# Modulation rows made in the first four units, one use of the transpose bank per unit, and another order of the loads

### Which function is being tuned?

```python
mod = (_silu(L0_c) @ L0_wmod).reshape(L0_c.shape[0], 6, 1, -1)
sa, ca, ga, sb, cb, gb = (mod[:, 0], mod[:, 1], mod[:, 2], mod[:, 3], mod[:, 4], mod[:, 5])
ga = (2 * (ga >= 0) - 1) * jnp.maximum(jnp.abs(ga), 0.25)
gb = (2 * (gb >= 0) - 1) * jnp.maximum(jnp.abs(gb), 0.25)
h = _layernorm(x, axis=-1) * (1 + ca) + sa
x = x + ga * _L0_attn_ref(h, L0_attn_Wk, L0_attn_Wv, L0_attn_Wo, L0_attn_gate, L0_attn_freqs)
h = _layernorm(x, axis=-1) * (1 + cb) + sb
x = x + gb * _L0_ffn_ref(h, L0_ffn_router_w, L0_ffn_gate_w, L0_ffn_up_w, L0_ffn_down_w)
```

### What does the change do?

Rows of the modulation: all nine steps in units 0 to 3, over the banks WO, WO + 1 and TP in turn; the operand `csb` moves into the buffer of `h2`. The transpose bank has one use in each of units 6 to 11: the product `fix` is made in two halves, in units 10 and 11. VectorE adds 1 to cb in unit 7 and finishes GB behind the blocks of the experts. SyncE issues the rows of x for group g + 2 right behind the store of group g - 1, and two experts' loads in each of groups 1 to 4.

```diff
--- before.py
+++ after.py
@@ -89,14 +89,12 @@
         xn2 = late[:, 14 * WIN:16 * WIN].rearrange("p (q d) -> p q d", q=Q)
         assert 16 * WIN <= LATE * KT * 2 * EH
 
-        MODE = 0
         EARLY = 8
         TW = WIN + 1
-        early = egu[:, MODE * KT * 2 * EH:(MODE + EARLY) * KT * 2 * EH]
-        assert MODE + EARLY == E - LATE and KT * 6 * D + KT * B * P + 7 * TW <= EARLY * KT * 2 * EH
+        early = egu[:, 0:EARLY * KT * 2 * EH]
+        assert EARLY == E - LATE == 8 and KT * 6 * D + 7 * TW <= EARLY * KT * 2 * EH
         wmod = early[:, 0:KT * 6 * D].rearrange("p (k n) -> p k n", k=KT)
-        csb = early[:, KT * 6 * D:KT * 6 * D + KT * B * P].rearrange("p (k b m) -> p k b m", k=KT, b=B)
-        ang = early[:, KT * 6 * D + KT * B * P:KT * 6 * D + KT * B * P + 7 * TW]
+        ang = early[:, KT * 6 * D:KT * 6 * D + 7 * TW]
         trow, whole = ang[:, 0:TW], ang[:, TW:3 * TW].rearrange("p (s t) -> p s t", s=2)
         angles = ang[:, 3 * TW:7 * TW].rearrange("p (k s t) -> p k s t", k=2, s=2)
 
@@ -136,6 +134,7 @@
         rows_flat = sb("xr_and_h2", [P, 2, Q, D])
         xr = rows_flat[:, 0, :, :]
         h2 = rows_flat[:, 1, :, :]
+        csb = h2.rearrange("p q d -> p (q d)").rearrange("p (k b m) -> p k b m", k=KT, b=B)
         xgT_flat = sb("xgT", [P, KT * WIN])
         h2T = sb("h2T", [P, KT, WIN])
         rw = sb("router_w", [P, KT, E])
@@ -241,10 +240,11 @@
         U, V, A, WO, TP = 0, 1, 3, 5, 7
         EP, EA = A, A + 1
         MISC = TP
-        MOD_STEP = {0: (0, 1), 1: (2,), 2: (3,)}
-        MOD_TP = {6: 4, 7: 5, 8: 6, 9: 7, 11: 2 * B}
+        MOD_STEP = {0: (0, 1), 1: (2, 3), 2: (4, 5), 3: (6, 7, 2 * B)}
+        MOD_BANK = (WO, WO + 1, TP)
         LAG = 4
         WVT_AT = (6, 7, 8, 9)
+        FIX_AT = (10, 11)
         TAB_AT = {0: (4,), 1: (5,), 2: (6,), 3: (7,)}
         ANGLE_AT = {0: (5,), 1: (6,), 2: (7,)}
 
@@ -323,9 +323,7 @@
                 return lg_copied, what[1] + 1
             if what[0] == "wvT":
                 return wvT_done, what[1] + 1
-            if what[0] == "mod":
-                return modr_copied, what[1] + 1
-            return fix_done, 1
+            return fix_done, what[1] + 1
 
         def tp_uses(u):
 
@@ -337,10 +335,8 @@
                 found.append(("ln1", g + 1, cb - 4))
             if u in WVT_AT:
                 found.append(("wvT", WVT_AT.index(u)))
-            if u in MOD_TP:
-                found.append(("mod", MOD_TP[u]))
-            if u == CB + 2:
-                found.append(("fix",))
+            if u in FIX_AT:
+                found.append(("fix", FIX_AT.index(u)))
             if cb == 7 and g >= 1:
                 found.append(("ln2", g - 1, 0))
             if cb == 0 and g >= 2:
@@ -388,16 +384,22 @@
             sp.dma_start(rw[:, :, :], router_d.rearrange("(k p) n -> p k n", p=P)).then_inc(wo_in, 16)
             sp.dma_start(wo[:, :, :], wo_d.rearrange("(c p) n -> p c n", p=P)).then_inc(wo_in, 16)
 
+            def next_rows(g):
+
+                sp.wait_ge(tp1_done, KT * g)
+                sp.dma_start(rows(xa[:, :, :]), x_v[:, g // NW, g % NW, :, :, :]).then_inc(xa_in, 16)
+
             for g in range(NG):
                 b, w = g // NW, g % NW
-                if g + 1 < NG:
-
-                    wait(sp, tp1_done, KT * (g + 1))
-                    sp.dma_start(rows(xa[:, :, :]), x_v[:, (g + 1) // NW, (g + 1) % NW, :, :, :]).then_inc(xa_in, 16)
-                if g:
+                if g == 0:
+                    sp.wait_ge(tp1_done, KT)
+                    sp.dma_start(rows(xa[:, :, :]), x_v[:, 0, 1, :, :, :]).then_inc(xa_in, 16)
+                else:
 
                     wait(sp, x2_done, g)
                     sp.dma_start(x2_w[:, (g - 1) // NW, (g - 1) % NW, :, :, :], rows(xr)).then_inc(x2_out, 16)
+                    if g + 2 < NG:
+                        next_rows(g + 2)
                     wait(sp, x2_out, 16 * g)
                     wait(sp, h2n_done, g)
                 sp.dma_start(rows(xr), x_v[:, b, w, :, :, :]).then_inc(xr_in, 16)
@@ -406,15 +408,16 @@
                     sp.wait_ge(zero_set, 1)
                 sp.dma_start(yz_v[:, g * (NZ // NG):(g + 1) * (NZ // NG), :],
                              xgT_flat[:, :].unsqueeze(1).to_broadcast([P, NZ // NG, ZR * D])).then_inc(zero_out, 16)
+                if g == 0:
+                    next_rows(2)
                 if g > 1:
                     wait(sp, h2_done, 2 * (g - 1))
                     sp.dma_start(h2_v[:, (g - 2) * Q:(g - 1) * Q, :], h2).then_inc(h2_out, 16)
-                if g == 1:
-                    for e in range(E - LATE):
-                        if e == MODE:
-
-                            sp.wait_ge(modr_mm, 2 * B + 1)
-                            sp.wait_ge(tab_done, CB)
+                if 1 <= g <= 4:
+                    if g == 1:
+                        sp.wait_ge(modr_mm, 2 * B + 1)
+                        sp.wait_ge(tab_done, CB)
+                    for e in range(2 * g - 2, 2 * g):
                         for half, src in enumerate((egate_d, eup_d)):
                             sp.dma_start(egu_v[:, e, :, half * EH:(half + 1) * EH],
                                          src[e, :, :].rearrange("(k p) n -> p k n", p=P)).then_inc(egu_in, 16)
@@ -483,9 +486,8 @@
             def modulation_rows(i):
 
                 b, n = i % B, i // B
-                bank = WO + i % 2 if i < B else TP
-                if i < B:
-                    wait(pe, modr_copied, i - 1)
+                bank = MOD_BANK[i % 3]
+                wait(pe, modr_copied, i - 2)
                 if i == 2 * B:
                     for j in range(2 * KT):
                         for k in range(KT):
@@ -511,7 +513,7 @@
                 if cb == CB - 1:
 
                     if g == 0:
-                        pe.wait_ge(fix_done, 1)
+                        pe.wait_ge(fix_done, KT)
                     for q in range(Q // 2):
                         for k in range(KT):
                             nc.tensor.matmul(ps[:, WO, q * D:(q + 1) * D], hT[:, g % 2, k, HW + q * P:HW + (q + 1) * P],
@@ -535,13 +537,12 @@
                     last = nc.tensor.transpose(ps[:, TP, n * P:(n + 1) * P], wv[:, k, cb * P:(cb + 1) * P], ident[:, :])
                 last.then_inc(wvT_mm, 1)
 
-            def even_fix():
+            def even_fix(k):
 
                 pe.wait_ge(wvT_done, CB // 2)
-                for k in range(KT):
-                    for cb in range(CB):
-                        last = nc.tensor.matmul(ps[:, TP, k * D:(k + 1) * D], wvT[:, cb, k * P:(k + 1) * P], wo[:, cb, :],
-                                                start=(k == 0 and cb == 0), stop=(cb == CB - 1), skip_group_check=True)
+                for cb in range(CB):
+                    last = nc.tensor.matmul(ps[:, TP, 0:D], wvT[:, cb, k * P:(k + 1) * P], wo[:, cb, :],
+                                            start=(cb == 0), stop=(cb == CB - 1))
                 last.then_inc(fix_mm, 1)
 
             def router(g):
@@ -578,10 +579,8 @@
                         router(what[1])
                     elif what[0] == "wvT":
                         transpose_wv(what[1])
-                    elif what[0] == "mod":
-                        modulation_rows(what[1])
                     else:
-                        even_fix()
+                        even_fix(what[1])
 
             def turns_of_keys(u):
 
@@ -626,9 +625,9 @@
                         pe.wait_ge(csb_done, 1)
                     for i in MOD_STEP[u]:
                         modulation_rows(i)
-                if u == 3:
+                if u == LAG:
                     pe.wait_ge(wo_in, 32)
-                    pe.wait_ge(modr_copied, B)
+                    pe.wait_ge(modr_copied, 2 * B + 1)
                 transpose_bank(u)
                 if u >= LAG:
                     project_out(u - LAG)
@@ -820,10 +819,10 @@
                                           scale=sfix[:, 2 * j + n:2 * j + n + 1])
                 last.then_inc(wvT_done, 1)
 
-            def copy_fix():
-
-                act.wait_ge(fix_mm, 1)
-                act.activation(fix[:, :, :].rearrange("p k d -> p (k d)"), ps[:, TP, :], ACT.Copy).then_inc(fix_done, 1)
+            def copy_fix(k):
+
+                act.wait_ge(fix_mm, k + 1)
+                act.activation(fix[:, k, :], ps[:, TP, 0:D], ACT.Copy).then_inc(fix_done, 1)
 
             def empty_bank(u):
 
@@ -838,10 +837,8 @@
                         copy_logits(what[1])
                     elif what[0] == "wvT":
                         copy_wvT(what[1])
-                    elif what[0] == "mod":
-                        copy_modulation(what[1])
                     else:
-                        copy_fix()
+                        copy_fix(what[1])
 
             def round_turns(u):
 
@@ -1165,12 +1162,13 @@
             for m in (2, 3):
                 table_angle(m)
 
```

(11 more changed lines are left out.)

### What did one profiled run look like?

One profiled execution on the slowest core, in us unless ns is written; L12 is line 12 of the kernel. 1 busy time (PEld: TensorE's weight loads), 2 busy tenths in 40 slices (PEclk: granted clock), 3 DMA queues, 4 the chain that ended last, 5 costly groups with the idle time before them and its releaser, 6 DMA issues.

```text
span 918.0 us, 11766 instructions
## 1 busy us (share of the span) xinstructions
PE 711.9 (78%) x2530; PEld 432.9 (47%) x2531; DVE 640.1 (70%) x1220; ACT 410.2 (45%) x1024; POOL 598.2 (65%) x668
## 2 busy tenths in 40 slices
PE   3786688758988889888899763138999999999900
PEld 2343355435655456554565552124665665555500
DVE  3698669969999999999999967992222222222258
ACT  3773443536845568445674411242333333333342
POOL 6675456847887878878778641245777777778610
PEclk9888999979999999999999885558999999999965
DMA  5543223854643746437464348802222222222287
GB/s 143 193 78 69 46 46 69 234 155 93 183 92 91 184 93 183 90 77 192 102 161 91 77 131 286 286 18 89 89 80 86 86 82 86 77 86 85 72 298 267
DMA packets 67613, 113.54 MB, mean 124 GB/s; under 512 B 8880, under 2 KB 46768, under 8 KB 67568
## 3 DMA queue, kind: packets, MB, share of 16 engines
q0 software_dynamic: 16656, 53.75, 26.1%
q1 hardware_dynamic: 48800, 59.27, 18.9%
q10 hardware_dynamic: 2112, 0.01, 0.1%
HBM read 48.66 MB, written 31.33 MB: 87 GB/s over the span
## 4 chain that ended last, share of the span: by engine, by line
PE 38%; DVE 19%; POOL 15%; issue 11%; DMA 10%; ACT 3%; SPq 2%; DVEq 1%; POOLq 0%; ACTq 0%
PE ps L708 16%; PE ps L724 7%; DMA position_heads<-egu 6%; POOL position_heads L1444 5%; PE ps L520 4%; POOL egu L1436 3%; PE ps L596 3%; POOL head_parts L1458 3%; PE ps L605 3%; DVE egu L1099 2%; PE ps L700 2%; PE ps L716 2%; DVE ps L1108 2%; DVE trig L1321 2%; SPq L419 2%
## 5 line engine op out<-in xcount | busy, mean ns | idle before, releaser
L596 PE MATMUL ps<-egu,attention_weights 128*128 128x512 f32 x256 | 133.5, 647 | 44.7 <-DVE turns L1059 43.4
L1444 POOL TENSOR_TENSOR position_heads<-egu,rotor_tables 128x1024 f32<-128x1024 f32 x64 | 139.6, 2181 | 43.8 <-DVE egu L1099 38.9
L520 PE MATMUL ps<-attention_weights,head_parts 128*128 128x256 f32 x512 | 134.7, 411 | 31.0 <-DVE xr_and_h L1052 25.2
L708 PE MATMUL ps<-egu,xgT 128*128 x316 | 152.5, 605 | 2.5 <-issue 1.1
L1368 DVE TENSOR_TENSOR head_parts<-head_parts,ps 128x256 f32<-128x256 f32 x79 | 33.3, 421 | 145.4 <-ACT head_parts L954 145.4
L605 PE MATMUL ps<-egu,attention_weights 128*128 128x512 f32 x256 | 128.8, 628 | 0.0
L520 PEld LDWEIGHTS ps<-attention_weights,head_parts 128*128 128x128 f32 x512 | 102.2, 208 | 51.1 <-DVE xr_and_h L1052 27.4
L1436 POOL TENSOR_TENSOR egu<-egu,rotor_tables 128x512 f32<-128x512 f32 x64 | 78.4, 1225 | 57.4 <-ACT egu L806 45.7
L1458 POOL TENSOR_TENSOR head_parts<-position_heads 128x512 f32<-128x512 f32 x63 | 96.6, 1534 | 16.5 <-DMA position_heads<-egu 16.5
L1552 POOL DMA_INDIRECT y_scratch<-xr_and_h,row_indices x79 | 78.7, 996 | 26.0 <-issue 20.8
L954 ACT ACTIVATE head_parts<-ps 128x256 f32<-128x256 f32 x79 | 30.3, 383 | 142.9 <-PE ps L708 142.9
(11 more groups left out here) (197 smaller groups left out, 1308.1 us busy)
## 6 DMA issues: line engine op xcount, KB each, us to landing
position_heads<-egu POOLq DMA_DIRECT2D x63, 512.0 KB, 4.6
y_scratch<-xgT SPq DMA_DIRECT2D x8, 1024.0 KB, 6.6
egu<-y_scratch SPq DMA_DIRECT2D x16, 512.0 KB, 7.9
xa<-in_L_attn_x_dram SPq DMA_DIRECT2D x8, 512.0 KB, 9.4
xr_and_h<-in_L_attn_x_dram SPq DMA_DIRECT2D x8, 512.0 KB, 4.4
x_scratch<-xr_and_h SPq DMA_DIRECT2D x8, 512.0 KB, 3.9
egu<-in_L_ffn_gate_w_dram SPq DMA_DIRECT2D x16, 256.0 KB, 6.5
egu<-in_L_ffn_up_w_dram SPq DMA_DIRECT2D x16, 256.0 KB, 6.9
```

What stands on the lines that cost most here:

```text
L520: last = nc.tensor.matmul(ps[:, WO + q // 2, (q % 2) * D:(q % 2 + 1) * D], mixed[:, u % 4, q * P:(q + 1) * P], wo[:, cb, :], start=(cb == ...
L596: last = nc.tensor.matmul(ps[:, U, :], wk[:, k, cb * P:(cb + 1) * P], hT[:, g % 2, k, :], start=(k == 0), stop=(k == KT - 1))
L708: last = nc.tensor.matmul(ps[:, 2 + (s - 1) % 2, :], xgT[:, k, (s - 1) % 4, :], egu_v[:, ds(e, 1), k, :], start=(k == 0), stop=(k == KT - 1))
L1444: gp.tensor_tensor(heads_p[:, s, :, :].rearrange("p r (par i) -> p r par i", par=2), sums_p[:, s, :, :].unsqueeze(2).to_broadcast([P, 2, 2 ...
```

### How long did it take before?

| | |
|---|---|
| median of 3 runs | 923.75 us (921.38 to 928.25) |
| profiled execution | 919.88 us, span 918.0 us |
| busy: PE, DVE, ACT, POOL | 711.9, 640.1, 410.2, 598.2 us |
| chain that ended last, by engine | PE 38%, DVE 19%, POOL 15%, issue 11%, DMA 10% |
| DMA moved | 113.54 MB, mean 124 GB/s |

### Did it help?

Run time went down by 3.5%.

The kernel after takes 891.56 us (median of 4 runs, 890.37 to 896.24), against 922.89 us for the kernel before beside it (921.38 to 928.25): a ratio of 0.9654, 95% interval 0.9626 to 0.9682. The profiled executions have spans of 918.0 and 890.4 us.

What follows compares the result with a forecast made beforehand. The prediction took VectorE to set the pace wherever nothing starves it. Gains of 15, 6 and 8 us less 4 us lost made 25 us, so 899 us, range 888 to 910.

Steps and rivals of the forecast that it cites:

- three of its terms: Gains: 15 us for waits in units 6 to 9, 6 us for GB, 8 us for the rows of x.
- two small ones: 4 us lost by five modulation steps in units 1 to 3; nothing expected in units 10 and 11.
- the main term: Units 6 to 9: one bank use per unit spares TensorE's waits and so most of VectorE's waits for rounded turns; 15 us.
- an expectation that weighed it so: Nearly empty second use, units 6 to 9: a 3.6 us wait exceeds TensorE's idle time by 1.7 us; about 7 us more.
- sending the rows of x ahead of the sixteen expert loads: SyncE's queue: rows leave about three units ahead of use, so VectorE's wait, 8.3 us at its longest, goes; 8 us gained.
- moving four operations on GB to the tail: Units 11 to 14: sign work leaves an always busy VectorE for the tail, where it waits for scattered rows; 6 us gained.
- five more steps of the modulation in units 1 to 3: Units 1 to 3: each step asks a ScalarE copy, a row costs TensorE 1.88 us, part shows; 4 us lost.
- nothing of units 10 and 11: Units 10 and 11: fix halved in the first, but its second half must be copied in unit 11 before the projection; nothing.

### Why was the prediction right?

The forecast was 899 us with a range of 888 to 910; 891.56 us were measured, 31.3 us gained instead of 25. Its mechanism was right and three of its terms had about the right size; two small ones were wrong. That the main term came out so exactly is in part luck, as shown below.

**The main cause.** The largest part of the gain, 15.1 of the 27.6 us between the two profiled executions, comes from units 6 to 9. There TensorE before used one PSUM bank twice in a unit: it transposed wv into the bank, waited for ScalarE to empty it (14.3 us in four waits), made a modulation row there, and only then made the next keys, which VectorE needs. The prediction gave this 15 us; VectorE's time from unit to unit fell from 45.37 to 30.30 us in sum. With the four rows put back in those units (and with them VectorE's 1 + cb in unit 10) the kernel took 913.2 us instead of 891.6. These 21.7 us are not a share of the 31.3: what the three main parts of the change cost when each is put back alone (21.7, 15.2 and 6.9 us) adds up to more than the whole gain.

**What in it costs.** The prediction named the wait, the row behind it and the keys behind both. The runs take these apart:

| in units 6 to 9 | kernel, us | sum of the four units, us |
|---|---|---|
| one use of the bank (the kernel after) | 891.6 | 30.3 |
| plus the matmuls of a row, no second wait | 893.3 | 30.3 |
| plus a second use of 4 columns, with its wait | 911.4 | 45.4 |
| the same second use, moved behind the next keys | 895.6 | 30.3 |
| rows again as the second use | 913.2 | 49.6 |

Without the wait the work is free; the wait is dear, but only where projection and next keys stand behind it. The keys are normally made a unit ahead, and that lead is what lets the engines overlap. ScalarE empties the bank only after the sines, the sines need VectorE's turns, and these need keys that TensorE had made behind the wait before. So the lead is lost and the unit runs as one ring through three engines: with the second use of 4 columns the four units last 10.3 to 13.1 us, where they last 6.4 to 8.2 without it. A wait of 3.75 us is thus not to be weighed against the 2 us that TensorE idles in such a unit; an expectation that weighed it so came to 7 us for the second use of 4 columns, and 19.8 were measured.

**The clock in this ring.** From 80 to 100 us the granted clock was 0.76 in the kernel with the second use of 4 columns and 0.99 in the kernel after: behind its wait of 3.75 us the projection took 3.76 us at the 1.2 GHz level, against 1.89 us at 2.4 GHz. That gaps between bursts of matmuls throw the clock back to 1.2 GHz is what the Trainium skill says in "TensorE: Matmul & The Clock Gate", section "HAM oscillation — how this bites in real kernels"; this trace agrees, with 3.76 against 1.89 us, though the gap there is a wait for a DMA and here one for ScalarE's copy. It lengthens the ring, and by much. Projection and keys behind the wait took 23.5 us in the four units of this kernel, and 3.6 us a unit where nothing held them up; so an estimate of the clock's share is 9 of the 15.1 us. No run keeps the ring at the higher clock, so the share stays an estimate.

It also shows the luck. In the kernel before, the four units last 45.4 us too, but differently made up: projection and keys took 15.5 us there, near full speed, and the row, which is not free behind a wait, took 9.6 us. With the rows put back the same instructions met a lower clock and the units took 49.6 us. The prediction reckoned its 15 us from the waits of the kernel before, and not from the ring or the clock.

**Rows of x.** The prediction gave 8 us to sending the rows of x ahead of the sixteen expert loads. Before, the load of the rows left the queue at 183.91 us, behind 16.4 us of issuing expert loads, and VectorE waited 8.3 us; after, it left at 141.69 us, in good time for its use at 165.38 us, and the unit is 7.3 us shorter. The queue of SyncE before, and then after (start us, us, instruction):

```profile
167.48 0.41 SPq L419 DMA_DIRECT2D egu<-in_L_ffn_gate_w_dram  x1
...
182.14 1.72 SPq L419 DMA_DIRECT2D egu<-in_L_ffn_up_w_dram  x1
183.91 0.65 SPq L396 DMA_DIRECT2D xa<-in_L_attn_x_dram  x1
```

```profile
141.69 0.61 SPq L390 DMA_DIRECT2D xa<-in_L_attn_x_dram  x1
```

The place in the queue is not the whole delay: once issued, this load took 9.9 us to land right behind the expert loads, and 4.0 us after. With the old order of the queue alone put back the wait was 12.1 us and the kernel took 15.2 us more: the sooner VectorE comes to such a load, the more it costs, so the terms of the sum depend on each other. The Trainium skill, "DMA: Bandwidth & Descriptors", section "Anatomy of one DMA — SWDGE (gpsimd) path", says that "any semaphore wait happens on the issuing sequencer before dispatch"; this trace agrees for SyncE's queue, which issued nothing between the store at 150.68 us and the next load at 166.08 us, where its program has two waits.

**GB.** The prediction gave 6 us to moving four operations on GB to the tail. Units 12 to 15 became 4.5 us shorter; the first of the four had stood in unit 11, where VectorE now waits in any case (2.30 us of waiting were left there with the four put back, 4.55 us without). In the tail the four end 9.85 us before VectorE's next work. With the four put back the kernel took 6.9 us more, but that includes units further on in which only the clock differed.

**The two wrong terms.** The prediction charged 4 us for five more steps of the modulation in units 1 to 3. They cost nothing that shows: unit 1 takes 6.91 us before and after, and unit 2 7.13 us against 8.20 (8.17 with the rows put back, without these steps). TensorE was busy 17.55 instead of 14.97 us from 40 to 60 us and its granted clock rose there from 0.77 to 1.00: the steps fill gaps in which it had idled. The 1.0 us lost up to unit 6 arose between VectorE's first two turns (5.23 us instead of 3.75), and not from the steps: two other kernels with the same steps had 3.75 us there, and the one with the rows put back, without them, 5.04 us. And the prediction expected nothing of units 10 and 11: unit 10 became 4.8 us shorter and unit 11 2.2 us longer, a net 2.6 us. The halved fix is the likely cause of most of it, since with 1 + cb back in unit 10 and the fix still halved unit 10 took 8.9 us, against 12.1 before and 7.3 after; no run put the fix back alone.

**What stays open.** Executions of one kernel lie 2 to 7 us apart, so differences of 2 us between medians say nothing, and from unit 19 on the attention varied by up to 6 us among the kernels (306.0 to 312.3 us) through single units of about 1 us in which the clock fell. Why they fall in some kernels and not in others was not settled.

### What carries over to other kernels?

In a pipeline of engines that each work in program order, look for the one instruction that gives the others their lead (here the keys of the next unit) and let no wait for a slower engine stand ahead of it; a second use of a shared buffer in the same step is such a wait, however little work it has. Weigh such a wait by following the ring of who needs whom until it closes, not by the idle time of the engine that waits. And in a queue with program order send the load that is needed next ahead of bulk loads that are needed late: here the wait for it grew from 8.3 to 12.1 us as the rest of the kernel got faster.

### What did the hardware show beside?

The same operations on GB took less in the tail than in the attention: the larger-than-zero test on 128x1024 fp32 0.69 us against 1.62, the limit 0.69 against 1.69, and the last product 1.23 against 2.14, while the absolute value took 1.23 and 1.18 us. GpSimd's own tensor operations run beside VectorE in the attention (13.7 of 20 us busy from 140 to 160 us in the kernel before) and are tiny in the tail; the sign row also lies in another buffer there. No run here shows which of these is the reason.
